# A recommendation tower on one core: two more of its 26 tables looked up by matmul in five of eight halves, with a ring of one-hot chunks

## The edit

Tables 23 and 24 (1,250 rows, ten chunks of 125 rows) are also kept in SBUF, split, and are looked up by matmul in halves 1, 2, 4, 5 and 7; in halves 0, 3 and 6 they are gathered as before. The three one-hot buffers of eight chunks become a ring of 22 chunks, reused when the table that last used a chunk is done. In half 0 the weights of layer 2 make room for the two tables and are split in half 1 instead. At the end, layer 3 of the half before and the dense terms of layer 1 change places with other work, and other PSUM banks are used. To make room in SBUF, a sample's rows in `embT` lie 27 apart instead of 32, `h2` shares `h1`'s memory, and the area for the gathers' descriptors is set to 4096 bytes.

```diff
-GATHERED = [t for t in range(TABLES) if t not in HOT]
-ORDER = GATHERED + HOT
+BIG_CH = 10
+BIG = [23, 24]
+GATHERED = [t for t in range(TABLES) if t not in HOT + BIG]
+ORDER = GATHERED + BIG + HOT
+CHUNKS = [HOT_CH] * NH + [BIG_CH] * NB
+LOOKED = (8, 10, 10, 8, 10, 10, 8, 10)
+RING = 22
+EARLY = 3
...
-        embT_all = sb("embT_all", [D, 2 * JT * SPG * ROWS + 1])
-        onehot = sb("onehot", [128, UNITS, HOT_CH, HALF], f32r)
+        embT = sb("embT", [D, 2, JT * SPG * SLOTS + 6])
+        onehot = sb("onehot", [128, RING, HALF], f32r)
+        big_hi = sb("big_hi", [HOT_K, NB, BIG_CH * D], f32r)
+        big_lo = sb("big_lo", [HOT_K, NB, BIG_CH * D], f32r)
...
-        h2 = sb("h2", [128, M2, HALF])
+        h2 = h1[:, 0:M2 * HALF].rearrange("p (m n) -> p m n", m=M2)
...
-                for n, table in enumerate(GATHERED):
+                for n, table in enumerate(ORDER[:TABLES - LOOKED[k]]):
                     pool.indirect_dma_start(
...
-                for n in range(NH):
-                    hot(k, n, False)
+                for n in range(LOOKED[k]):
+                    hot(k, n)
...
+            def look_up(out, high, low, at, count):
+                for c in range(count):
+                    for side, part in enumerate((high, low)):
+                        mm = nc.tensor.matmul(out, part[:, c * D:(c + 1) * D], onehot[0:HOT_K, (at + c) % RING, :],
+                                              start=(c == 0 and side == 0), stop=(c == count - 1 and side == 1))
...
                 if m == 0:
-                    pe.wait_ge(h1_ready, M1 * (q + 1))
                     misc_bank(q, LAYER2)
...
+                for c in range(first, last):
+                    if m == 0:
+                        pe.wait_ge(h1_ready, M1 * q + c + 1)
...
                 if last:
-                    turn_and_layer2(k, 1, q, M1 - 1)
+                    turn(k, 1, 0, 2)
+                    layer2(q, 0, 0, M1)
+                    turn(k, 1, 2, 4)
+                    layer2(q, 1, 0, M1 - 1)
...
+                    for m in range(M1 - 1):
+                        product(END_LAYER1[m], terms1(m, 0), stop=False)
+                    turn(k, 1, 4, GR)
+                    layer2(q, 1, M1 - 1, M1)
                 gram(k, 1)
-                if last:
-                    layer3(q)
...
+            def one_hots(first, last):
+                for chunk in range(first, last):
+                    k = max(i for i in range(NHALF) if chunks_before(i) <= chunk)
+                    i = table_of(chunk) - tables_before(k)
+                    c = chunk - chunks_before(k, i)
+                    old = chunk - RING
+                    if old == 0 or (old > 0 and table_of(old) != table_of(old - 1)):
+                        dve.wait_ge(hot_done, table_of(old) + 1)
+                    row = c if i < NH else HOT_CH + c
+                    out = nc.vector.tensor_scalar(onehot[0:HOT_K, chunk % RING, :], ids_cast[0:HOT_K, i * HALF:(i + 1) * HALF],
+                                                  row_id[0:HOT_K, row:row + 1], None, ALU.is_equal)
...
             def first_half():
                 dense_rows(0)
...
-                split(TJ)
+                split(BIG_A)
...
+                one_hots_ahead(1, 0, 4)
+                split(BIG_B0)
...
             def half(k):
                 q, p, last = k - 1, k - 2, k == NHALF - 1
+                one_hots_rest(k)
+                if k == 1:
+                    split(W2)
                 if p >= 0:
-                    h1_lo_out(p, 0)
-                    h1_lo_out(p, 1)
-                one_hot_again(k, UNITS)
-                if p >= 0:
-                    h1_lo_out(p, 2)
-                    h1_lo_out(p, 3)
-                for n in range(UNITS + 1, NH):
-                    one_hot_again(k, n)
+                    for i in range(M1):
+                        h1_lo_out(p, i)
                 dense_rows(k)
...
-    nc = _bacc.Bacc("TRN2", target_bir_lowering=False, num_devices=1)
+    nc = _bacc.Bacc("TRN2", target_bir_lowering=False, num_devices=1, dynamic_dma_scratch_size=4096)
```

More of the change, by code:

```diff
@@ L50, with row_groups, group_of, group_rows_through @@
 HOT = [6, 8, 10, 11, 17, 19, 21, 25]
-GATHERED = [t for t in range(TABLES) if t not in HOT]
-ORDER = GATHERED + HOT
-NG, NH = len(GATHERED), len(HOT)
-TGROUPS = [list(range(a, min(a + 4, NG))) for a in range(0, NG, 4)]
-GR = len(TGROUPS)
+BIG_CH = 10
+BIG = [23, 24]
+GATHERED = [t for t in range(TABLES) if t not in HOT + BIG]
+ORDER = GATHERED + BIG + HOT
+NB, NH = len(BIG), len(HOT)
+NG = len(GATHERED) + NB
+LOOK = HOT + BIG
+CHUNKS = [HOT_CH] * NH + [BIG_CH] * NB
+LOOKED = (8, 10, 10, 8, 10, 10, 8, 10)
+RING = 22
+EARLY = 3
+def row_groups(k):
+    count = TABLES - LOOKED[k]
+    first = [list(range(a, a + 4)) for a in range(0, 12, 4)]
+    return first + ([list(range(12, 16)), list(range(16, 18))] if count == NG else [[12, 13], [14, 15]])
+def group_of(k, n):
+    return next(g for g, rows in enumerate(row_groups(k)) if n in rows)
+def group_rows_through(k, g):
+    return sum(len(row_groups(i)[g]) for i in range(k + 1))
+def tables_before(k):
+    return sum(LOOKED[:k])
+def copies_before(k):
+    return tables_before(k) // 2
+def chunks_before(k, i=0):
+    return sum(sum(CHUNKS[:n]) for n in LOOKED[:k]) + sum(CHUNKS[:i])
+def table_of(chunk):
+    k = max(i for i in range(NHALF) if chunks_before(i) <= chunk)
+    return tables_before(k) + max(i for i in range(LOOKED[k]) if chunks_before(k, i) <= chunk)
+GR = (NG + 3) // 4
 GPB = 8
 GB = JT // GPB
-UNITS = 3
-HB = (NH + 1) // 2
 TURNS = "a" * GR + "avavavav"[:GR]
@@ L214, in dots_part, with dots_bank @@
             return dots[64 * side:64 * side + 64, :, at:at + GPB]
-        def dots_bank(b, side):
-            v = DOTS_PS[b % 4][64 * side:64 * side + 64, 0:GPB * 32].rearrange("p (g c) -> p c g", g=GPB)
+        def dots_bank(tile, b, side):
+            v = DOTS_PS[tile][b % 4][64 * side:64 * side + 64, 0:GPB * 32].rearrange("p (g c) -> p c g", g=GPB)
             return v[:, 0:COLS, :]
         jobs = [(n % RAW, HOT_K, HOT_CH * D, hot_hi[:, n, :], hot_lo[:, n, :]) for n in range(NH)]
-        jobs.append((2, 128, M1 * H2, w2_hi[:, :], w2_lo[:, :]))
+        jobs.append((0, HOT_K, BIG_CH * D, big_hi[:, 0, :], big_lo[:, 0, :]))
+        part = BIG_CH // 2 * D
+        jobs.append((2, HOT_K, part, big_hi[:, 1, 0:part], big_lo[:, 1, 0:part]))
         jobs.append((1, 128, 2 * H1, w1p_hi[:, 0:2 * H1], w1p_lo[:, 0:2 * H1]))
+        jobs.append((2, HOT_K, part, big_hi[:, 1, part:], big_lo[:, 1, part:]))
         jobs.append((2, FK[2], H1, w1p_hi[0:FK[2], 2 * H1:3 * H1], w1p_lo[0:FK[2], 2 * H1:3 * H1]))
         jobs.append((1, 128, H1, w1d_hi[:, :], w1d_lo[:, :]))
-        TJ, NJ, FOLD = NH, len(jobs), len(jobs) - 1
+        jobs.append((2, 128, M1 * H2, w2_hi[:, :], w2_lo[:, :]))
+        BIG_A, BIG_B0, W1P, BIG_B1, W1P_LAST, FOLD, W2 = range(NH, NH + 7)
+        TJ, NJ = NH, len(jobs)
+        TABLE_JOBS = [*range(NH), BIG_A, BIG_B0, BIG_B1]
+        NEEDS = [*range(NH), BIG_A, BIG_B1]
         def landed(slot, through):
-            return sum(32 if j < TJ else 16 for j in range(through + 1) if jobs[j][0] == slot)
+            return sum(32 if j in TABLE_JOBS else 16 for j in range(through + 1) if jobs[j][0] == slot)
         def staged(eng, j):
@@ L242, in load_cast @@
             def load_cast(part, half, first=0):
-                a, b = (first * HALF, UNITS * HALF) if part == 0 else (UNITS * HALF, NH * HALF)
+                a, b = (first * HALF, EARLY * HALF) if part == 0 else (EARLY * HALF, (NH + NB) * HALF)
                 src = ids_hot[bass.ds(half, 1), a:b]
@@ L253, in _ @@
             sources = [tables[t].rearrange("(p c) d -> p (c d)", c=HOT_CH) for t in HOT]
-            sources.append(w2.rearrange("(a p) n -> p a n", p=128))
+            big = [tables[t].rearrange("(p c) d -> p (c d)", c=BIG_CH) for t in BIG]
+            sources += [big[0], big[1][:, 0:part]]
             sources.append(w1_pairs[0:256, :].rearrange("(a p) n -> p a n", a=2))
+            sources.append(big[1][:, part:])
             sources.append(w1_pairs[256:, :])
             sources.append(w1_dense.rearrange("(a p) n -> p a n", a=2))
+            sources.append(w2.rearrange("(a p) n -> p a n", p=128))
             def load_job(j):
@@ L290, in _ @@
             load_job(7)
-            sp.wait_ge(onehot_ready, UNITS)
+            load_job(BIG_A)
+            load_job(BIG_B0)
+            sp.wait_ge(onehot_ready, EARLY)
             load_cast(0, 1)
@@ L295, in _ @@
             sp.dma_start(b2s[:, :], b2).then_inc(s_consts, 16)
-            for j in range(TJ, NJ):
+            for j in range(W1P, NJ):
                 load_job(j)
@@ L359, in gather @@
                 pool.nop(nofuse=True)
-                for n, table in enumerate(GATHERED):
+                for n, table in enumerate(ORDER[:TABLES - LOOKED[k]]):
                     pool.indirect_dma_start(
```

(129 more changed lines are left out.)

79 lines of the change are left out of this document (37 added, 42 removed).

## What the kernel has to compute

```python
e  = jnp.stack([tbl_f[ids[:, f]] for f in range(26)], axis=1)      # (2048, 26, 128)
sd = jnp.einsum('bfd,bd->bf', e, dense)
ss = jnp.einsum('bfd,bgd->bfg', e, e)
z  = jnp.concatenate([dense, sd, ss[:, iu, ju]], axis=1)           # iu, ju: pairs f < g
h  = jnp.concatenate([z, dense], axis=1)                           # 607 features
h  = jnp.maximum(h @ W_top1 + b_top1, 0.0)                         # 512
h  = jnp.maximum(h @ W_top2 + b_top2, 0.0)                         # 256
y  = h @ W_top3
```

## The kernel as it stood

| | before |
|---|---|
| median of three runs | 406.69 us |
| the profiled execution's own time | 409.43 us |
| its span in the trace | 407.4 us |
| TensorE (PE) busy | 326.2 us (80%) |
| GpSimd (POOL) busy | 286.5 us (70%) |
| VectorE (DVE) busy | 235.3 us (58%) |
| ScalarE (ACT) busy | 141.2 us (35%) |
| mean granted TensorE clock | 0.929 |
| moved by DMA | 43.90 MB, mean 108 GB/s |

### One profiled run, no edit

One profiled execution on the slowest core, in us unless ns is written; L12 is line 12 of the kernel. 1 busy time (PEld: TensorE's weight loads), 2 busy tenths in 40 slices (PEclk: granted clock), 3 DMA queues, 4 the chain that ended last, 5 costly groups with the idle time before them and its releaser, 6 DMA issues.

```text
span 407.4 us, 14068 instructions
## 1 busy us (share of the span) xinstructions
PE 326.2 (80%) x6073; PEld 304.9 (75%) x6073; DVE 235.3 (58%) x718; ACT 141.2 (35%) x302; POOL 286.5 (70%) x295
## 2 busy tenths in 40 slices
PE   0875649874999878988899878997899768988787
PEld 0764549763898878878898768886798667888787
DVE  5996759762296616953396626954396615911323
ACT  2345412430414314162424414161414414162422
POOL 6777877777777777777777777777777777777000
PEclk9999669986899889996999989998999989998989
DMA  7995516331354134332354234341354133431000
GB/s 202 261 249 170 165 47 174 92 115 53 108 142 130 48 92 124 99 119 55 106 144 130 56 91 120 102 121 54 101 148 131 48 92 96 128 124 49 21 3 1
DMA packets 39675, 43.90 MB, mean 108 GB/s; under 512 B 26709, under 2 KB 31086, under 8 KB 39615
## 3 DMA queue, kind: packets, MB, share of 16 engines
q1 hardware_dynamic: 30399, 24.12, 21.1%
q0 software_dynamic: 9216, 18.89, 17.1%
HBM read 38.13 MB, written 4.85 MB: 106 GB/s over the span
## 4 chain that ended last, share of the span: by engine, by line
POOL 34%; PE 30%; DVE 17%; issue 14%; DMA 4%; ACT 1%; POOLq 0%; DVEq 0%
POOL emb L361 34%; DVE onehot L805 15%; PE misc_ps L474 12%; PE turn_ps L410 4%; PE hot_ps L391 4%; DMA emb<-tbl,index 3%; PE dots_ps L430 3%; PE hot_ps L430 3%; DVE h_lo L784 2%; PE hot_ps L474 1%; PE misc_ps L527 1%; PE dots_ps L474 1%; PE turn_ps L474 1%; ACT h_hi L649 1%; DMA index<-ids_tiles 0%
## 5 line engine op out<-in xcount | busy, mean ns | idle before, releaser
L361 POOL DMA_INDIRECT emb<-tbl,index x288 | 285.8, 992 | 89.3 <-issue 86.3
L805 DVE TENSOR_SCALAR onehot<-ids_cast,row_id 125x256 fp32r<-125x256 int32 x512 | 160.2, 380 | 16.5 <-PE hot_ps L391 13.3
L391 PE MATMUL hot_ps<-onehot,hot_hi 125*128 125x256 f32 x512 | 130.0, 293 | 21.4 <-DVE hot_lo L784 14.3
L391 PE MATMUL hot_ps<-onehot,hot_lo 125*128 125x256 f32 x512 | 126.3, 286 | 0.0
L391 PEld LDWEIGHTS hot_ps<-onehot,hot_hi 125*128 125x128 f32 x512 | 99.4, 194 | 27.1 <-issue 16.8
L391 PEld LDWEIGHTS hot_ps<-onehot,hot_lo 125*128 125x128 f32 x512 | 99.6, 195 | 0.0
L410 PE MATMUL turn_ps<-ident,emb 128*128 128x128 f32 x288 | 49.0, 307 | 28.9 <-DMA emb<-tbl,index 21.8
L410 PEld LDWEIGHTS turn_ps<-ident,emb 128*128 128x128 f32 x288 | 37.2, 159 | 34.3 <-DMA emb<-tbl,index 24.0
L649 ACT ACTIVATE embT_all<-hot_ps 128x256 f32<-128x256 f32 x64 | 28.3, 524 | 90.2 <-PE hot_ps L391 87.5
L649 ACT ACTIVATE embT_all<-turn_ps 128x512 f32<-128x512 f32 (+1 forms) x64 | 39.2, 649 | 41.8 <-PE turn_ps L410 41.7
L430 PE MATMUL dots_ps<-embT_all 128*32 128x26 f32 x2048 | 31.4, 201 | 19.0 <-issue 18.3
(11 more groups left out here) (112 smaller groups left out, 352.2 us busy)
## 6 DMA issues: line engine op xcount, KB each, us to landing
ids_cast<-ids_hot SPq DMA_DIRECT2D x9, 640.0 KB
spill<-dots SPq DMA_DIRECT2D x28, 169.0 KB
emb<-tbl,index POOLq DMA_INDIRECT x288, 2.5
ids_cast<-ids_hot SPq DMA_DIRECT2D x8, 384.0 KB, 3.8
dots<-tbl SPq DMA_DIRECT2D x3, 448.0 KB
pairs_all<-tbl SPq DMA_DIRECT2D x3, 448.0 KB
dense<-dense_t SPq DMA_DIRECT2D x9, 128.0 KB, 2.2
h<-tbl SPq DMA_DIRECT2D x2, 448.0 KB
```

The source lines that it names most:

```text
L361: pool.indirect_dma_start(emb[:, t, n * D:(n + 1) * D], None, tables[table], bass.IndirectOffsetOnAxis(index[:, t, table:table + 1], 0)).t ...
L391: mm = nc.tensor.matmul(out, part[:, c * D:(c + 1) * D], onehot[0:HOT_K, unit, c, :], start=(c == 0 and part is high), stop=(c == HOT_CH - ...
L805: out = nc.vector.tensor_scalar(onehot[0:HOT_K, n % UNITS, c, :], ids, row_id[0:HOT_K, c:c + 1], None, ALU.is_equal)
```

## Forecast, written ahead of the run

GpSimd's gathers were taken to bound the steady halves before, TensorE after, leaving halves 1 to 6 at 276 us; with half 0 level and the last half's terms, some 3 us less gave 403 us, range 391 to 413 us.

## On the chip

New time over old: 1.034, so slower.

The changed kernel takes 422.0 us in the median of ten runs (418.36 to 430.97), against 407.29 us before: 1.034 times the time before, with a 95% interval of 1.030 to 1.038. The prediction was 403 us, with a range to 413.

The account below looks back on a forecast made before the run.

Parts of the forecast that it names:

- The gathers bound the kernel before.: Steady halves before the change: GpSimd binds, 36 gathers of about 1.3 us each filling a half's 46 us without a gap.
- TensorE takes over, and most of the 25.6 us of gathers is not saved.: Steady halves: 20 gathers fewer take 25.6 us off GpSimd's queue, but TensorE becomes the bound and the steady part gains nothing.
- VectorE's 62 one-hots beyond the ring keep just ahead of TensorE.: Lookup of a ten-table half: VectorE writes the chunks that do not fit the ring in time for TensorE; no time given.
- price of 0.136 us for a matmul: TensorE's lookup: a table of eight chunks took 2.18 us in 16 matmuls, so 0.136 us each.
- 5.4: Lookup of a ten-table half: two extra tables of ten chunks add 40 x 0.136 = 5.4 us.
- Halves 1 to 6 sum to 276 us, as before.: Steady part: four halves of 47.7 us and two of 42.7 make 276 us, against 6 x 46 = 276 us before.
- the 47.7 forecast: Each half of ten tables: 47.7 us, from 42.7 for eight tables, plus 5.4 of matmuls, less 0.4 of transposes.
- the 3.3 us forecast: Steady halves: without gather waits 46 - 2.55 = 43.4 us, and about 0.7 us more from layer matmuls gives 42.7.
- Half 0 about level: First half, where the extra tables load: expected to take about as long as before.
- The last half 5 us longer, less 3 us of waiting and 2 to 4 us at the end.: Last half: adds 5 us of lookup, loses about 3 us of gather wait; the reordered end saves 2 to 4 us.
- Some 3 us less in all.: Whole kernel: steady part unchanged, half 0 about level and the last half's terms together save some 3 us.
- The way to the other side: Ten-table halves: table loading in half 0 and the tight ring add about 2 us each, about 417 us; chance 0.15.

## Review

### Why the prediction was wrong

The main cause: the lookup of two more tables is paced by VectorE, which writes a one-hot chunk in 0.312 us in the mean, and not by TensorE, which uses one in 0.24 us. In the five halves of ten tables the lookup grew by 6.9 to 10.8 us each, and by 41.9 us over halves 1 to 7, while the time between the two stages of dot products, where TensorE had waited for gathers, fell by 29.0 us. With 14 one-hots of each half of ten left unwritten the kernel took 0.988 of the time before (0.983 to 0.992), and with a ring of 32 chunks instead of 22 it took 0.993 (0.987 to 0.999), against 1.034 for the change as it is.

- **The gathers bound the kernel before.** Right. GpSimd issued 36 gathers in a half of 46.1 us, one every 1.28 us, and never waited longer than 0.3 us for VectorE to stage indices.
- **TensorE takes over, and most of the 25.6 us of gathers is not saved.** Right that most is not saved: with nine tenths of the extra lookup left out, but the 20 gathers gone, the kernel took 0.970 (0.962 to 0.978), about 11 us less than with eight tables everywhere. But in the lookup VectorE took over, not TensorE.
- **"VectorE's 62 one-hots beyond the ring keep just ahead of TensorE."** This is the step that failed, and the forecast gave no figures for it. By its price of 0.136 us for a matmul, TensorE's 168 matmuls for ten tables take 22.8 us. VectorE's chain is longer than that: 2.1 us until the first table frees its part of the ring, 62 x 0.312 us of one-hots, and 2.65 us for the last table, which starts when its last one-hot is written; that makes 24.1 us, and 24.3 us was measured. The price was too high besides. It came from a table of 16 matmuls in 2.18 us, which include a slower start after a wait for VectorE and the full length of the last matmul; in a row a matmul took 0.121 us, and with one-hots left out TensorE needed 20.4 us for the whole lookup. So the lookup of a half of ten grew by about 7 us and not 5.4, and 3.9 us of its 24.3 were lost to VectorE's pace. VectorE's own pace has two parts: 0.26 us for a chunk, and about 0.2 us more whenever a gather ends. At 0.26 us throughout the same chain would take 2.1 + 62 x 0.26 + 2.65 = 20.9 us, an estimate from these figures; no run tests it. The Trainium skill, in VectorE: DVE Perf Modes (The TRN2 errata), gives an operation of VectorE from SBUF to SBUF 58 cycles plus its elements divided by the factor of its perf mode, at 0.96 GHz. For 256 elements that is an estimate of 327 ns at one element a cycle and 194 ns at two; the trace has 262 ns from start to start where no gather ends, between the two, and which mode ran is not shown.
- **Halves 1 to 6 sum to 276 us, as before.** Before they took 280.0 us, as a half is not 46 us throughout, and after 284.7 us (from the first lookup at 60.5 us to that of the last half at 345.2 us). Halves 2 and 4 of ten took 46.7 and 47.4 us, near the 47.7 forecast, but by two errors that cancel: the lookup was longer than forecast, and the time between the dot products fell by about 6 us, more than the 3.3 us forecast. In halves 5 and 6 it fell by only 1.3 and 2.0 us: TensorE first stood idle for 2.2 and 2.4 us, without a wait that the profile shows, and the granted clock was 0.86 and 0.75 between the dot products, against 1.00 there in halves 2 and 4; the first twelve matmuls of layer 1 there took 2.56 and 2.23 us instead of 1.43. Half 5 so took 50.3 us, half 1 48.9, and the two of eight tables 45.7 in the mean instead of 42.7.
- **Half 0 about level.** Right for its end (first lookup of half 1 at 60.5 us, 61.3 before), but half 1's lookup took 27.6 us, 3.2 more than the next: VectorE waited 2.7 us for its ids, whose load was queued behind layer 2's weights. Loading them earlier took that wait away, but the lookup then started 2.3 us later and ended no earlier, and no gain could be measured (1.045, 1.032 to 1.057).
- **The last half 5 us longer, less 3 us of waiting and 2 to 4 us at the end.** It went from 66.1 to 72.4 us: 7.5 us more lookup, 1.0 us less between the dot products, 0.8 us less after them. The 3 us were never there to lose: in the last half of the kernel before no wait of TensorE is for a gather. The reordered end was worth under a microsecond. With eight tables there its lookup fell by 6.4 us, but the half only by 1.8, so the loss there is not explained by the lookup alone; this is open.
- **Some 3 us less in all.** The forecast's terms sum to 0 to 2 us less, not 3. Its lookups were to grow by 5 x 5.4 = 27 us and grew by 41.9. These 15 us are as large as the miss: the profiled execution became 10.2 us longer, where 3 us less were forecast.
- **The way to the other side.** The rival named, the load of the two tables in half 0 and the tight ring adding 2 us to each half of ten, had a chance of 0.15 and was put at 417 us, though five such halves on top of 403 us give 413. Its part on the ring is what came: the lookup was 1.5 to 2.1 us longer than forecast in each of four such halves and 5.4 us in half 1. That the kernel freed of VectorE's pace came near the forecast 403 us (0.988 of the time before with 14 one-hots left out) is partly luck: TensorE's lookup had been priced 2.4 us too high in each half of ten, while the last half and the halves at a lower clock took longer than forecast.

### What to carry to other kernels

Price a stage by the engine that feeds it: count the pieces that do not fit in the buffer ahead, times the feeder's time for one, plus the consumer's first and last part; here each chunk beyond the ring cost 0.312 us although TensorE needed 0.24 us. Look at the feeder's single steps too: here every fourth one was longer, and each of those ended with a gather on a third engine. Do not take the consumer's price from a stage where the chain of waits runs through its feeder; read it between two of its instructions that waited for nothing. And work taken from a binding queue is worth only the distance to the next bound: 25.6 us of gathers were worth about 11 us.

### What the runs showed of the hardware

TensorE, at a granted clock of 1.00, took a 256-column fp32r matmul with its own 128-column weights every 0.121 us over 168 in a row, with VectorE writing one-hots beside it for 18 of the 20.4 us. In the lookup with a ring of 32 chunks, at a granted clock of 0.92, the same 168 took 21.9 us.

VectorE's one-hots (125 x 256, int32 to fp32r) start 0.26 us apart in a row. A step takes 0.46 us in the mean when a gather of GpSimd ends within it: of the steps of 0.38 us and more, all 87 of the kernel before and all 115 of the changed one end 0.03 to 0.04 us after the end of a gather. What holds VectorE back there was not tested.

An area of 4096 bytes for the gathers' descriptors showed no cost: the mean gather took 979 ns of GpSimd, 992 before. Rows of a sample 27 floats apart instead of 32 showed none either: a matmul of the dot products reads them in 197 ns in the mean, in 197 to 201 before.
